# Fewer row maxima ahead of attention, third maxima in the steps of the first head pair

## The diff under test

The lead ends after 24 maxima, those of blocks 0 and 1 (`LEAD0`). In the first pair a step makes three maxima where `UNITS0` says so: in steps 0 to 20 two of every three, and in steps 24 and 36. From there on the order is that of before. The third maximum stands behind the step's product with the values. The negation for block 2 stands in step 8 of every pair, before in step 4. The two maxima that stood ahead of the last key rows in the lead fall away too.

```diff
+LEAD0 = MAX_END[1]
+UNITS0 = [(3, 3, 2)[s % 3] if s <= 20 else 2 + (s in (24, 36)) for s in range(NSTEP)]
+assert LEAD0 + sum(UNITS0) == NMAX + LEAD
...
-        T_AT = {4: (2,), 20: (3,), 32: (0, 1)}
+        T_AT = {8: (2,), 20: (3,), 32: (0, 1)}
...
         def max_units(iv, k):
 
             par, s_ = divmod(k, NSTEP)
-            for j in range(2):
-                m = LEAD + 2 * s_ + j
+            first = iv == 0 and par == 0
+            for j in range(UNITS0[s_] if first else 2):
+                m = (LEAD0 + sum(UNITS0[:s_]) if first else LEAD + 2 * s_) + j
                 if iv == LAST and par + m // NMAX > 1:
                     return
                 yield NMAX * par + m, (par + m // NMAX) % 2, m % NMAX
+
+        def units_end(iv, k):
+
+            par, s_ = divmod(k, NSTEP)
+            return LEAD0 + sum(UNITS0[:s_ + 1]) if iv == 0 and par == 0 else NMAX * par + LEAD + 2 * s_ + 2
...
+            def max_step(iv, par, at, mpar, m):
+                if m == 0:
+                    e.wait_ge(ld_a1[mpar], iv * 32 + 32 * (2 if par else 1))
+                if m in BLOCK_STARTS:
+                    e.wait_ge(ld_bm[MAXES[m][0]], iv * 32 + 16 * (at // NMAX) + 16)
+                if iv == 0 and at == MAX_END[NB - 2]:
+                    e.wait_ge(ld_a1[0], 32)
+                e.wait_ge(mx_read, LEAD0 if iv == 0 and at == LEAD0 else iv * (2 * NMAX) + (at - 1))
+                max_unit(m, mpar, mx_bank(m))
...
                         if iv == 0 and unit < S_RING:
-                            e.wait_ge(mx_read, LEAD - LEAD_RING + 1 + (unit - (LEAD - LEAD_RING)) % LEAD_RING)
+                            e.wait_ge(mx_read, LEAD0 - LEAD_RING + 1 + (unit - (LEAD0 - LEAD_RING)) % LEAD_RING)
...
                         if hd < len(units):
-                            at, mpar, m = units[hd]
...
-                            e.wait_ge(mx_read, LEAD if iv == 0 and at == LEAD else iv * (2 * NMAX) + (at - 1))
-                            max_unit(m, mpar, mx_bank(m))
+                            max_step(iv, par, *units[hd])
                     if not (iv == 0 and k < 2):
                         pv(iv, k - 2)
+                    for unit in units[2:]:
+                        max_step(iv, par, *unit)
...
-            lead(2 * LEAD_RING, MAX_END[1] + 2)
+            lead(2 * LEAD_RING, LEAD0)
...
             transpose_rows().then_inc(misc_done, 2)
-            lead(MAX_END[1] + 2, LEAD)
             bodies(steps)
...
-            for m in range(LEAD):
+            for m in range(LEAD0):
                 if m == 2 * LEAD_RING:
                     evac_k(NT - 1, 1, NT // 2 - 1)
-                if m == MAX_END[1]:
-                    negate(0, (0, 1), m, dv0 + 2)
                 max_read(m, 0, m + 1, lead_bank(m))
+            negate(0, (0, 1), LEAD0, dv0 + 2)
...
-                        reads = NMAX * par + LEAD + 2 * s_ + 2
+                        reads = units_end(iv, k)
...
-                        negate(r, blocks, iv * (2 * NMAX) + reads, iv * 8 + (dv0 + 2 + 4 * par + {4: 1, 20: 2, 32: 4}[s_]))
+                        negate(r, blocks, iv * (2 * NMAX) + reads, iv * 8 + (dv0 + 2 + 4 * par + {8: 1, 20: 2, 32: 4}[s_]))
```

## The program it belongs to

```python
q = _rmsnorm((x @ Wq).reshape(B, T, H, D), q_rms_w)
k = _rmsnorm((x @ Wk).reshape(B, T, H, D), k_rms_w)
v = (x @ Wv).reshape(B, T, H, D)
gate = softplus(einsum('bthd,hd->bht', k, u_n) / sqrt(D))
bias = -dist[None, None] * omega_eff[None, :, None, None] * gate[:, :, None, :]
bias = where(causal, bias, -inf)
scores = einsum('bihd,bjhd->bhij', q, k) / sqrt(D) + bias
attn = softmax(scores, axis=-1)
y = einsum('bhij,bjhd->bihd', attn, v).reshape(B, T, H * D) @ Wproj
```

## Where the time went without the edit

| | before |
|---|---|
| median of 3 runs | 1026.75 us |
| profiled execution | 1026.17 us |
| its span | 1024.4 us |
| TensorE matmul busy (PE) | 969.1 us, 95% |
| VectorE busy (DVE) | 874.6 us, 85% |
| ScalarE busy (ACT) | 671.5 us, 66% |
| GpSimd busy (POOL) | 594.6 us, 58% |
| chain that ended last | PE 59%, DVE 16%, issue 10%, POOL 8% |

### Profiler output for the unedited kernel

The page is one execution under the profiler, slowest core; times in us unless marked ns, Lnnn a source line. Parts: engine busy times, 40 slices in busy tenths (PEclk is TensorE's granted clock), DMA queues, the critical chain, the costliest instruction groups (busy, mean ns, idle before and its releaser), DMA issues.

```text
span 1024.4 us, 21222 instructions
## 1 busy us (share of the span) xinstructions
PE 969.1 (95%) x7762; PEld 589.7 (58%) x7762; DVE 874.6 (85%) x1697; ACT 671.5 (66%) x1144; POOL 594.6 (58%) x547
## 2 busy tenths in 40 slices
PE   4899999979999999999999999999999999998995
PEld 3777777744445545445445455544544545996663
DVE  6788888887998899899799789789799786784898
ACT  4577777735666666666666766666666667556883
POOL 5888896645655655654754655755656657102453
PEclk8999999989999999999999999999999999998998
DMA  4244455494024015014112302402401100100002
GB/s 168 78 155 134 136 165 164 154 260 103 17 62 111 17 43 131 18 42 109 39 42 77 73 22 64 105 22 63 106 22 46 54 2 1 25 1 1 2 0 83
DMA packets 89806, 74.62 MB, mean 73 GB/s; under 512 B 7255, under 2 KB 85063, under 8 KB 89703
## 3 DMA queue, kind: packets, MB, share of 16 engines
q1 hardware_dynamic: 87591, 69.07, 23.9%
q0 software_dynamic: 1536, 2.11, 0.9%
q10 hardware_dynamic: 576, 2.10, 0.5%
HBM read 46.64 MB, written 27.61 MB: 72 GB/s over the span
## 4 chain that ended last, share of the span: by engine, by line
PE 59%; DVE 16%; issue 10%; POOL 8%; ACT 3%; DMA 2%; SPq 1%; POOLq 0%; ACTq 0%; DVEq 0%
PE PS L1200 19%; PE PS L1181 10%; PE PS L1235 9%; PE PS L1240 9%; PE PS L1303 4%; DVE acc L443 3%; DVE mxp L1527 3%; PE PS L1212 3%; POOL KT L737 2%; DVE PS L1524 2%; POOL E L629 1%; DVE h1l L1631 1%; PE PS L1331 1%; POOL E L623 1%; PE PS L1238 1%
## 5 line engine op out<-in xcount | busy, mean ns | idle before, releaser
L964 ACT ACTIVATE PB<-PS,bts 128x512 f32<-128x512 f32 (+3 forms) x640 | 382.1, 621 | 170.1 <-PE PS L1240 156.3
L443 POOL TENSOR_TENSOR acc<-acc,PB 128x512 f32<-128x512 f32 (+3 forms) x304 | 330.0, 1097 | 147.6 <-ACT PB L964 143.1
L1527 DVE TENSOR_REDUCE mxp<-PS 128x1 f32<-128x512 f32 x384 | 257.3, 685 | 67.3 <-PE PS L1181 67.1
L1200 PE MATMUL PS<-PB,V 128*64 128x512 f32 (+3 forms) x1280 | 288.9, 529 | 0.0
L1181 PE MATMUL PS<-A,BM 128*64 128x512 f16 (+3 forms) x1280 | 227.4, 355 | 10.4 <-DVE mxp L1527 5.7
L1235 PE MATMUL PS<-B,A 128*64 128x512 f16 (+3 forms) x1280 | 229.0, 348 | 1.8 <-DVE mxp L1527 1.2
L1240 PE MATMUL PS<-B,A 128*64 128x512 f16 (+3 forms) x1280 | 229.1, 348 | 0.0
L443 DVE TENSOR_TENSOR acc<-acc,PB 128x512 f32<-128x512 f32 (+1 forms) x208 | 174.8, 840 | 6.0 <-ACT PB L964 5.6
L1235 PEld LDWEIGHTS PS<-B,A 128*64 128x64 f16 x1280 | 78.4, 110 | 93.6 <-issue 54.9
L1524 DVE CUSTOM_DVE_ANT_0 PS<-PS,mask_m 128x128 f32<-128x128 f32 (+3 forms) x256 | 123.6, 493 | 1.0 <-PE PS L1181 0.9
L1240 PEld LDWEIGHTS PS<-B,A 128*64 128x64 f16 x1280 | 77.1, 110 | 69.5 <-issue 40.3
(11 more groups left out here) (212 smaller groups left out, 1441.2 us busy)
## 6 DMA issues: line engine op xcount, KB each, us to landing
v_d<-VS SPq DMA_DIRECT2D x16, 512.0 KB, 3.3
qT_d<-STQ SPq DMA_DIRECT2D x8, 1024.0 KB, 5.8
kT_d<-STK SPq DMA_DIRECT2D x8, 1024.0 KB, 7.3
B<-qT_d SPq DMA_DIRECT2D x32, 256.0 KB, 4.1
A<-kT_d SPq DMA_DIRECT2D x32, 256.0 KB, 2.8
V<-v_d SPq DMA_DIRECT2D x32, 256.0 KB, 3.4
BM<-qT_d SPq DMA_DIRECT2D x32, 128.0 KB, 4.9
B<-qT_d SPq DMA_DIRECT2D x32, 128.0 KB, 3.6
```

Of the source, the lines that this page charges most:

```text
L443: eng.tensor_tensor(dst, dst, src, ALU.add).then_inc(added(iv, k, hd)[0], 1)
L964: a.activation(PB[:, unit % P_RING, c0:], s_bank(unit)[:, c0:], ACT.Exp, bias=bts[:, par, hd, s_:s_ + 1], scale=0.125).then_inc(exp_done, 1)
L1200: last = pe.matmul(o_bank(b)[rows, c0:], V[:, j, rows], PB[:, (2 * k + hd) % P_RING, c0:], start=j == 0, stop=j == block_tiles(b) - 1)
L1527: v.tensor_reduce(to, src, AX.X, ALU.max).then_inc(mx_read, 1)
```

## Measured

About level: a run takes 0.38% more time than it did.

The changed kernel took 1030.47 us (median of 6 runs, 1029.33 to 1031.61) against 1026.74 us for the kernel before (6 runs beside it): a ratio of 1.0038, 95% interval 1.0028 to 1.0048. It is slower by 3.7 us.

A forecast was written before the change was run, and what follows sets the result against it. The row of maxima was taken to bound the start, then full TensorE, joined by VectorE in steps 12 to 20, the first pair; 1.7 + 3.3 + 0.3 - 2.5 = 2.8 us slower, 1029.5 us, range 1026.0 to 1032.5.

The forecast's parts named there:

- The start hangs on the row, not on VectorE: Up to step 0: the first score matmul waits for the row's four transfers, issued no earlier and landed at about 233.7 us.
- The gain of 2.5 us at the start: Lead and steps 0 to 2: removing 16 maxima frees two waits on VectorE, 1.23 and 0.90 us, partly replaced, and some backlog.
- The price of 5.3 us in the pair: First pair: extra maxima cost 1.7 us in steps 0 to 11, 3.3 in steps 12 to 20, 0.3 for the last two.
- Where VectorE is as full as TensorE each costs a reduction.: Steps 12 to 20: six extra maxima each cost about a 0.685 us reduction, 4.1 us less some slack: 3.3 us.
- The later row for block 2 costs nothing: Every pair: block 2's later row has as many steps ahead of its use as block 3's, so it costs 0 us.
- The other side: Start and first pair: early row, 4.5 us backlog gone, only some 2 us of matmuls paid; 1024.3 us; chance of faster 0.12.

## Review

### Why the prediction was right, and where its terms were off

The prediction, slower by 2.8 us to 1029.5 us in a range of 1026.0 to 1032.5, held: 1030.47 us were measured, 3.7 us more than before. The main cause is the one it named: 16 maxima left a stretch in which TensorE waited for a row's transfers anyway and came to stand in the first pair, where TensorE is full. Steps 4 to 39 of that pair took 77.62 us instead of 72.18. But the start gained almost nothing, and in the profiled executions the second pair began 5.37 us late, not 2.8. That the time came out as near as it did is in part luck: between there and the end some of this delay was made up, in a way that the prediction did not have.

- **The start hangs on the row, not on VectorE.** Right: the transfers were issued at 229.05 us, before at 229.02, and step 0 began when they had landed, at 232.81 us. It had put the landing at 233.7; from the start of the last issue, 231.11 us, it took 1.7 us and not 2.8.
- **The gain of 2.5 us at the start.** This is the term that was mis-sized. Less about 0.6 us for the three extra maxima in steps 0 to 3, at the prediction's own 0.2 us each, 1.9 us should by its terms have been left at step 4; 0.07 us were (242.49 for 242.56 us). The 1.27 us of the earlier start were spent in steps 0 to 3, 9.68 us for 8.48. The prediction left out TensorE's clock. The kernel before around its step 0 (length, busy us of PE, PEld, DVE, ACT and POOL, granted clock):

```profile
228.20:231.60 3.40, 3.40 (x20) 0.93 (x16) 3.40 (x10) 0.00 (x0) 0.00 (x0) 0.50 0.73 211
231.60:235.00 3.40, 1.75 (x12) 0.56 (x12) 3.40 (x11) 0.41 (x2) 0.00 (x0) 1.00 0.21 64
235.00:238.40 3.40, 2.73 (x18) 1.46 (x20) 1.93 (x6) 1.26 (x3) 0.00 (x0) 0.51 0.82 238
```

In both kernels the clock fell to 0.50 (1.2 of 2.4 GHz) near 228.3 us. Before, TensorE was then busy with the 16 maxima, the clock was back at 1.00 from 231.6 us, and 3.4 us of steps 0 to 3 ran at 0.51. Without the 16 maxima TensorE did nothing from 225.0 to 228.3 us and 0.28 us of work from there to step 0; the clock stayed at 0.50, and 5.8 us of steps 0 to 3 ran at it. Filling that time with matmuls that nobody reads kept the clock at 1.00, took steps 0 to 3 to 7.50 us and the kernel to 1028.59 us. With its clock held so, the changed kernel reaches step 4 1.8 us ahead of the kernel before (240.75 for 242.56 us). That is not the worth of the shorter lead alone, since the kernel before was not run with its own clock held. The two banks cost something in these steps as well: with a third bank they took 7.79 us at a clock of 0.81, with two banks and short third matmuls 8.71 us at 0.84. The Trainium skill, TensorE: Matmul & The Clock Gate, section "HAM oscillation — how this bites in real kernels", describes the pattern: waits for transfers between stretches of matmuls let the gate throttle TensorE, and the next stretch starts cold. The trace agrees in the main: TensorE waited here first for VectorE and then for the row's transfers, and step 0 began at a granted 0.50.

- **The price of 5.3 us in the pair.** Near in its sum (5.44 us in steps 4 to 39, and some in steps 0 to 3), but its parts erred both ways, so that the sum is partly luck. It was 1.7 us of matmuls in steps 0 to 11, a reduction of 0.685 us for each of six maxima in steps 12 to 20, less some slack, 3.3 us, and 0.3 us for the last two. Measured: 2.3 us in steps 4 to 11, 2.6 in steps 12 to 20, 1.1 in steps 24 to 39, and 0.45 us less in steps 21 to 23. About 2.6 us of the 5.44 are the matmuls: 13 extra maxima with the columns of 12 full ones, at 0.22 us each. The Trainium skill, TensorE: Matmul & The Clock Gate, section "Back-to-back issue gap", gives for a matmul of N columns by itself a gap of N / 2.4 + 2.5 ns to the next at full clock, 216 ns for 512, and about 131 ns in a sustained stream. The trace's 0.22 us, for the two matmuls of a maximum that start together on the two halves of the array, agrees with the first figure.
- **"Where VectorE is as full as TensorE each costs a reduction."** This step failed, though its 3.3 us were not far from the 2.6 measured. With the third reductions cut to 32 columns VectorE had 1.5 us less to do in steps 12 to 20, and they fell by only 0.5 us. VectorE was busy for 19.18 of 21.42 us there, and before for 17.76 of 18.86: it had more idle time with more to do. The other 2.8 us of the 5.44 are put down to waits of TensorE ahead of maxima: two banks serve a step's maxima, and a third maximum in a step needs back the bank of the first before VectorE, which takes its work in the program's order, has come to it. The waits of TensorE on VectorE's reductions from 238 to 320 us (in total, times, longest), in the changed kernel, then with the third maxima in other steps, with two banks and with three:

```profile
PE PS L1190 <- DVE mxp L1539: 1.5, 4, 0.8
```

```profile
PE PS L1191 <- DVE mxp L1540: 1.0, 4, 0.4
```

```profile
PE PS L1198 <- DVE mxp L1559: 0.2, 1, 0.2
```

The kernel before has none there. These are only the waits that stand out as idle time; since the ends of matmuls are modelled, a part hides in busy time. Three runs bear the banks out. Third maxima of almost no length, in matmul and reduction, still left 2.6 us of excess; reducing the third later, so that its bank came free later, cost 1.6 us more; and with the same steps for the third maxima a third bank took 1.3 us from steps 4 to 39 and the kernel from 1030.45 to 1028.39 us, part of the latter by the clock. So of the 2.8 us the third bank accounts for 1.3 and the choice of steps for about 0.6; some 0.8 us stay without a cause shown. A third bank for the changed kernel's own steps brought only 0.28 us there, but the banks it borrowed made the sums wait for 0.6 us.
- **Which steps hold a third maximum** mattered too, and the prediction did not look at it: other steps, with two banks, took 0.7 us from steps 4 to 39. The long wait that went stood in step 18. The changed kernel's VectorE rows ahead of it:

```profile
271.77 0.69 DVE L1539 TENSOR_REDUCE mxp<-PS 128x1 f32<-128x512 f32 x1 [0.38 <-PE PS L1190]
272.38 1.39 DVE L452 TENSOR_TENSOR acc<-acc,PB 128x512 f32<-128x512 f32 x1
273.69 0.68 DVE L1567 TENSOR_TENSOR OT<-PS,R 128x512 f32<-128x512 f32 x1
274.30 0.67 DVE L1539 TENSOR_REDUCE mxp<-PS 128x1 f32<-128x512 f32 x1
```

GpSimd's row beside the long addition:

```profile
271.95 1.27 POOL L452 TENSOR_TENSOR acc<-acc,PB 128x512 f32<-128x512 f32 x1 [2.61 <-ACT PB L973]
```

The reduction of step 16's third maximum, for which VectorE had waited 0.38 us, is followed by a long addition and by an output that falls due there; the next reduction ends at 274.97 us, and TensorE's first maximum of step 18 begins at 275.02. With the third maxima in other steps there was none in steps 15 and 16, and this wait was gone.

- **The later row for block 2 costs nothing.** Right: the second pair took 80.09 us, 80.08 before.
- **The other side**, a kernel of 1024.3 us, needed the row to land near 232.5 us, VectorE's slack to take the reductions and the backlog of the first steps to go. The first nearly came true, at 232.81 us. The 2.8 us of waits beyond the matmuls speak against the second, the clock against the third.

What stays open: about 0.8 us of excess in steps 4 to 39 with three banks beyond the matmuls, and how much of the 1.2 us between the 5.4 us of delay at the second pair and the 4.2 us of the spans returns in every execution. In the two profiled ones 0.9 us of it lies behind attention, with a shorter stretch at half clock.

### What to carry to other kernels

Work that stands in a wait costs little, and moving it to a full engine is not free, however well it spreads there: price it at the engine's issue rate (here 0.22 us for each full maximum), and ask what the wait becomes when it is empty. A third item in a step that has two buffers can cost more than its own length (here 5.44 us for 2.6 us of matmuls), because the first's buffer is needed back within the same step; count the buffers per step before adding to it. And idle time put ahead of a dense stretch can come back as a lower clock in it: read the granted clock of the first steps, not only their start.

### What the hardware showed unexpectedly

A start that was 1.27 us earlier was worth 0.07 us four steps later, by way of the clock: after 3.3 us without a matmul and 4.5 us with 0.28 us of work, TensorE ran the next 5.76 us at a granted 0.50; with 26 matmuls added in the gap, so that TensorE was busy for 3.10 of 3.30 and 3.34 of 4.90 us, it stayed at 1.00, and steps 0 to 3 came out 2.2 us shorter.

VectorE's addition of 512 columns took 1.39 us at 272.38, and 0.68 us at 269.21 and at 275.37; GpSimd added from 271.95 to 273.22 beside the long one. The whole trace of the changed kernel shows a rule in this: of the 144 such additions 112 began while a tensor operation of GpSimd was running, and every one of them ended 0.54 to 0.64 us after that operation, however long that made it (up to 1.79 us); the other 32 took 0.68 to 0.69 us. So the addition, which reads two tensors, appears to wait for GpSimd's operation to end. No run took GpSimd's work away to try it.
